# Fold phase of a sharded layer: the three small products behind each power go from VectorE to GpSimd

### What does this kernel compute?

```python
q = jnp.einsum('bnd,de->bne', x, w_q)            # e = 2*H*KD = 2048 columns
mean = jnp.mean(q, axis=(0, 1))
var = jnp.var(q, axis=(0, 1))
q = (q - mean) * jax.lax.rsqrt(var + BN_EPS) * bn_gamma + bn_beta
q = q.reshape(b, n, 2, H, KD).transpose(2, 0, 1, 3, 4)
sim = jnp.einsum('pbnhd,hkpd->pbnhk', q, keys)   # 32 keys per head and half
sx, ix = jax.lax.top_k(sim[0], TOPK)
sy, iy = jax.lax.top_k(sim[1], TOPK)
...
```

### What does the change do?

GpSimd makes scale, scaled mean and shift of a group right behind that group's power, each waiting for the one before; VectorE keeps product, sum, guard and scaled keys, and the guard now stands right behind the sum. TensorE and ScalarE are untouched.

```diff
--- before.py
+++ after.py
@@ -1789,6 +1789,15 @@
             for k in range(G):
                 pool.wait_ge(ve_ready, k + 1)
                 nc.gpsimd.tensor_tensor(inv[:, span(k)], var_e[:, span(k)], w["mhalf"][:, span(k)], ALU.pow).then_inc(inv_ready, 1)
+                if k == 0:
+                    pool.wait_ge(vec_kept, 2)
+                pool.wait_ge(inv_ready, k + 1)
+                nc.gpsimd.tensor_tensor(scale[:, span(k)], gT[:, span(k)], inv[:, span(k)], MUL).then_inc(scale_ready, 1)
+                pool.wait_ge(mean_ready, k + 1)
+                pool.wait_ge(scale_ready, 2 * k + 1)
+                nc.gpsimd.tensor_tensor(mean_s[:, span(k)], mean[:, span(k)], scale[:, span(k)], MUL).then_inc(scale_ready, 1)
+                pool.wait_ge(scale_ready, 2 * k + 2)
+                nc.gpsimd.tensor_tensor(shift[:, span(k)], bT[:, span(k)], mean_s[:, span(k)], SUB).then_inc(shift_ready, 1)
 
         @block.scalar
         def _(act):
@@ -1875,36 +1884,19 @@
                 dve.wait_ge(var_ready, k + 1)
                 V.tensor_scalar(var_e[:, span(k)], var[:, span(k)], 0.0, EPS_BN, MAX, ADD).then_inc(ve_ready, 1)
 
-            def scales(k):
-                if k == 0:
-                    dve.wait_ge(vec_kept, 2)
-                dve.wait_ge(inv_ready, k + 1)
-                V.tensor_tensor(scale[:, span(k)], gT[:, span(k)], inv[:, span(k)], MUL).then_inc(scale_ready, 1)
-
             def scaled_keys(k):
                 g, m = groups[k]
                 dve.wait_ge(scale_ready, 2 * k + 1)
                 V.tensor_tensor(keysS[:, span(k), :], keysT[:, g % PH:g % PH + m, :, g // PH], bc(scale[:, span(k)], 2, NK), MUL).then_inc(keys_ready, 1)
-                dve.wait_ge(mean_ready, k + 1)
-                V.tensor_tensor(mean_s[:, span(k)], mean[:, span(k)], scale[:, span(k)], MUL).then_inc(scale_ready, 1)
-
-            def shifts(k):
-                dve.wait_ge(scale_ready, 2 * k + 2)
-                V.tensor_tensor(shift[:, span(k)], bT[:, span(k)], mean_s[:, span(k)], SUB).then_inc(shift_ready, 1)
 
             for it in range(G + 3):
                 if inside(it, G):
                     product(it)
-                if inside(it - 3, G):
-                    scales(it - 3)
                 if inside(it - 1, G):
                     variance(it - 1)
+                    guard(it - 1)
                 if inside(it - 3, G):
                     scaled_keys(it - 3)
-                if inside(it - 1, G):
-                    guard(it - 1)
-                if inside(it - 3, G):
-                    shifts(it - 3)
             dve.wait_ge(w_ready, 1)
             V.tensor_copy(w["wkey"][:], pw[:].rearrange("p g k -> p (g k)"))
 
```

### What does the profiler show before the change?

How to read it: one execution, slowest core, us unless ns; L and a number is a source line. 1 busy time by engine, 2 the same in 40 slices (tenths; PEclk the granted TensorE clock), 3 DMA queues, 4 the chain that set the end, 5 groups by cost and what they waited for, 6 DMA issues and landing times. The chain is left out here.

```text
span 667.8 us, 12500 instructions; the slowest of 8 cores (662.8 to 667.8 us)
## 1 busy us (share of the span) xinstructions
PE 578.4 (87%) x3964; PEld 451.4 (68%) x3964; DVE 523.5 (78%) x1465; ACT 383.4 (57%) x755; POOL 480.9 (72%) x605
## 2 busy tenths in 40 slices
PE   5999999999998999999999999868888877837577
PEld 4765655666655787778877777668877776415567
DVE  3777877777776889888888888845999985589954
ACT  3585576767755565665565665648999742123331
POOL 3357666666565889999999998953899984357760
PEclk9999999999999799999999999989999997555565
DMA  8300000000002101111240111010111110000000
GB/s 226 84 2 1 2 0 2 2 0 1 2 0 66 35 32 36 36 61 33 53 155 33 32 64 33 11 39 1 33 49 48 49 32 1 0 0 2 6 5 9
DMA packets 15041, 21.37 MB, mean 32 GB/s; under 512 B 2384, under 2 KB 9600, under 8 KB 14848
## 3 DMA queue, kind: packets, MB, share of 16 engines
q1 hardware_dynamic: 14976, 20.58, 10.2%
HBM read 20.12 MB, written 0.39 MB: 31 GB/s over the span
## 5 line engine op out<-in xcount | busy, mean ns | idle before, releaser
L1092 POOL TENSOR_TENSOR qry_weigh<-qry_qf,qry_ksb 128x512 f32<-128x512 f32 x64 | 94.2, 1472 | 0.7 <-issue 0.5
L1141 ACT ACTIVATE qry_qf<-qry_qf 128x512 f32<-128x512 f32 x64 | 40.2, 629 | 86.0 <-DVE qry_qf L1018 86.0
L537 POOL TENSOR_TENSOR key_half<-key_sq 128x256 f32<-128x256 f32 x64 | 46.9, 732 | 58.6 <-ACT key_sq L782 58.5
L1253 PEld LDWEIGHTS mid_O<-w_G,qry_qnT 128*128 128x128 f32 x512 | 61.5, 191 | 5.6 <-ACT qry_qnT L1166 3.2
L1253 PE MATMUL mid_O<-w_G,qry_qnT 128*128 128x128 f32 x512 | 62.9, 276 | 1.6 <-ACT qry_qnT L1166 1.5
L1096 POOL TENSOR_TENSOR qry_wsum<-qry_weigh 128x256 f32<-128x256 f32 x64 | 60.7, 948 | 5.0
L673 PE MATMUL mid_E<-key_arg,w_h 128*128 128x512 f32 x128 | 60.0, 592 | 0.0
L1084 POOL TENSOR_TENSOR qry_shift<-qry_sq 128x256 f32<-128x256 f32 x64 | 48.5, 759 | 15.0 <-ACT qry_sq L1135 14.9
L380 DVE TENSOR_REDUCE key_rmax<-mid_D 128x1 f32<-128x512 f32 x64 | 43.8, 685 | 18.6 <-PE mid_D L91 18.6
L1030 DVE SCALAR_TENSOR_TENSOR qry_qn<-qry_qf,qry_den 128x1024 f32<-128x1024 f32 x32 | 50.8, 1586 | 1.1
L397 DVE TENSOR_TENSOR key_arg<-mid_D,key_diag 128x512 f32<-128x512 f32 x64 | 44.2, 691 | 2.2
(11 more groups left out here) (308 smaller groups left out, 1751.6 us busy)
## 6 DMA issues: line engine op xcount, KB each, us to landing
qry_ksb<-ks_rows SPq DMA_DIRECT2D x16, 512.0 KB, 3.9
ffn_rows<-mod_rows SPq DMA_DIRECT2D x16, 256.0 KB, 3.2
w_wq<-in_L_ffn_w_q SPq DMA_DIRECT2D x1, 1024.0 KB, 12.0
w_x<-in_L_attn_x SPq DMA_DIRECT2D x1, 768.0 KB, 10.9
w_G<-in_L_attn_Wk SPq DMA_DIRECT2D x1, 512.0 KB, 3.5
w_G<-in_L_attn_Wq SPq DMA_DIRECT2D x1, 512.0 KB, 7.3
w_G<-in_L_attn_Wv SPq DMA_DIRECT2D x1, 512.0 KB, 10.1
w_G<-in_L_attn_Wo SPq DMA_DIRECT2D x1, 512.0 KB, 11.7
```

The source lines that it names most:

```text
L537: nc.gpsimd.tensor_tensor(half[:, u, :, :], heads[:, :, 0:DH // 2], heads[:, :, DH // 2:DH], ADD).then_inc(sq_halved, 1)
L1092: nc.gpsimd.tensor_tensor(weigh[:, cols], qf[:, n % 3, cols], ksb[:, b % 2, cols], MUL).then_inc(weighed, 1)
L1253: last = nc.tensor.matmul(pO[:, 0, 0:D], qnT[:, p, :], kv[:, b, p, :], start=(p == 0), stop=(p == PAIRS - 1))
```

### How fast was the old version?

| | us |
|---|---|
| time, median of 3 runs | 669.09 (668.4 to 669.42) |
| the profiled execution, its own time | 669.62 |
| its span, slowest core (7) | 667.8 |
| spans of all cores | 662.8 to 667.8 |
| PE / DVE / ACT / POOL busy | 578.4 / 523.5 / 383.4 / 480.9 |
| fold phase, first `pc` matmul to end of `bkey` | 559.13 to 574.25 |

### What did the forecast say?

GpSimd was to set the fold phase's pace: from 563.26, four groups of 1.69 us and one of 1.54, then the last power, scale, keys and matmuls, end near 573.65, 1.8 us later; 670.9 us predicted, range 669.6 to 672.3.

### What happened to the run time?

The edit hardly moved the run time (+0.41%).

| | before | after |
|---|---|---|
| median time, all runs of both (us) | 668.87 | 670.76 |
| ratio after / before | | 1.0041, 95% interval 1.0024 to 1.0057 |
| first power to first shift matmul, core 7 / mean of 8 cores (us) | 8.50 / 8.63 | 10.73 / 10.73 |
| that stretch, lowest and highest core | 7.93 to 9.11 | 10.73 to 10.75 |
| first scores matmul of the experts phase to the end, mean of 8 cores | 93.31 | 92.89 |

The kernel became 0.41% slower; on 668.87 us that is 2.7 us (1.6 to 3.8). In the traces the stretch of the fold phase from the first power to the first shift matmul grew by 10.73 - 8.63 = 2.10 us and the experts phase shrank by 0.42 us, together 1.7 us, inside the interval at its lower end.

A forecast was written before the change was run, and what follows sets the result against it.

The forecast's parts named there:

- forecast of a slowdown: Whole kernel: 670.9 us predicted, against 669.1 us if the time stays; chance of slower 0.60.
- The fold phase ends on TensorE, with the last scaled keys waiting 1 us for it: Fold phase before the change: last scaled keys at 570.12, last 16 matmuls end at 571.83, last group waits about 1 us.
- A group of three costs GpSimd 1.69 us: Fold phase on GpSimd: power 0.85 us plus three small operations of 0.28 us each, about 1.69 us.
- VectorE's three operations are worth nothing: Fold phase: VectorE loses three small operations per group; no gain credited once GpSimd sets the pace.
- The last four matmuls take 0.19 us each: End of fold phase on TensorE: 3.03 / 16 = 0.19 us per matmul, four ending near 573.65.
- The clock is at 0.50 there already, so no further loss from it: End of fold phase: clock already at 0.50 before the change, so no further loss expected from it.
- forecast growth of 1.8 us: End of fold phase: last matmuls end near 573.65, 1.8 us behind the 571.83 before the change.

### Why the forecast of a slowdown was right, and which terms were off

**The main cause.** In the fold phase, where each of six groups of columns gets its variance to the power -1/2 (the power) and then scale, scaled mean and shift, GpSimd went from an engine with slack to the one that sets the pace. Each group now costs it a power (0.85 us, 0.70 for two blocks) and three small operations, each waiting for the one before and about 0.27 us long with its gap: 1.70 to 1.77 us a group of three, against 1.3 to 1.44 us in which VectorE did the whole of its share before. The next power stands behind them, though its input has long been there. The stretch from the first power to the first of the matmuls over the shifts, which is in the path to the end, grew from a mean of 8.63 us to 10.73 us. Three runs show it. With the same load put on GpSimd alone, and VectorE left as it was, the stretch is 10.32 us and the kernel 0.31% slower (0.19 to 0.42%). With one more small operation a group on GpSimd it is 12.10 us, 0.27 us for each of the five that stand ahead of the sixth scale; its time, 0.33% above the kernel before, doesn't part it from the changed kernel. With the same work but all powers and scales first it is 9.39 us, and the time is that of the kernel before within 0.16%.

**"The fold phase ends on TensorE, with the last scaled keys waiting 1 us for it": right before the change for most cores, but the wait was 0.6 us in core 7.** From the end of the last scaled keys (570.12) to the first shift matmul (571.76) it took 1.63 us; in the changed kernel, where the last four matmuls start at once, 1.05 us. The cores differ: in core 4, whose clock was at 1.00 until then, the shift matmuls came 0.69 us behind the keys and there was hardly a wait; in cores 2, 3 and 6 they came 2.2 us behind. This slack is one of two that keep GpSimd's added time from showing in full. The other is GpSimd's own idle time. Fifteen small operations stand ahead of the sixth power and add 4.4 us there; 1.6 us of it fill pauses that GpSimd had between its powers, so the sixth power starts 2.7 us later (8.45 us behind the first instead of 5.72). Of the 2.8 us by which the last scaled keys are then late, core 7's wait for TensorE takes 0.6, and the stretch grows by 2.2 us.

**"A group of three costs GpSimd 1.69 us": right, a little low.** The power starts are 563.01, 564.78, 566.51, 568.06, 569.76 and 571.46; the sixth comes 8.45 us behind the first, where the forecast had 8.30. A like operation in another phase (0.20 us with 0.08 us idle) was a fair price for it. The Trainium skill, page "GPSIMD Engine Reference", section 4.1 on engine selection, sends elementwise work on tiles to VectorE and puts GpSimd at about half its speed for two inputs. The trace agrees on the direction; at 128x3 elements the ratio is smaller, 0.194 us against 0.155 us for the same product, and the loss lies in the queue behind the operation, not in that difference.

**"VectorE's three operations are worth nothing": right.** VectorE waits 3.6 us for scales, so whatever it saves goes into waiting; putting its old order back left the stretch at 10.82 us.

**"The last four matmuls take 0.19 us each": the mis-sized term.** The 0.19 us was the mean of 16 matmuls that straddled a fall of the clock. Core 7 of the changed kernel runs six of them in 0.85 us (0.14 each) while the granted clock is 1.00, and six in 1.49 us (0.25 each) once it is at 0.50:

```profile
566.44 0.85 PE L1846 MATMUL fold_pw<-fold_keysS,w_wqT 128*128 128x32 f32 x6
...
569.53 1.49 PE L1846 MATMUL fold_pw<-fold_keysS,w_wqT 128*128 128x32 f32 x6 [1.06 <-DVE fold_keysS L1890]
```

So four take 1.0 us and not 0.76. This and the 0.15 us above, less about 0.05 us by which the last scale and keys were quicker than forecast, make the stretch 10.73 us where the forecast came to 10.39.

**"The clock is at 0.50 there already, so no further loss from it": right for the changed kernel, but the time before the change depended on the clock.** The stretch before the change was the longer, the earlier the core's clock fell from 1.00 to 0.50 (2.4 to 1.2 GHz), since its end was TensorE's work. Five of the eight cores before the change:

| core | clock at 0.50 from (us behind the first power) | stretch (us) |
|---|---|---|
| 4 | 7.8 | 7.93 |
| 0 | 6.5 | 8.44 |
| 7 | 6.4 | 8.50 |
| 3 | 5.6 | 9.02 |
| 2 | 5.1 | 9.11 |

In the changed kernel the clock also fell, between 5.0 and 6.5 us behind the first power, and all cores have 10.73 to 10.75 us: where GpSimd sets the pace, the clock no longer shows, save in the last four matmuls. Core 7, from which the forecast was made, had an 8.50 near the mean, by luck; the cores' growth ranges from 1.6 to 2.8 us.

**What the forecast left out.** The experts phase got shorter by 0.42 us (93.31 to 92.89), though neither its code nor its data changed. So that the forecast growth of 1.8 us is close to the 1.7 us of the traces is in part luck: it put the growth of the stretch too low (2.1 us as a mean, 2.2 on core 7), and the shorter experts phase made up for it. And the new order on VectorE does have a price: with all three operations back on VectorE, but in that order, the kernel is 0.27% slower than before (0.17 to 0.38%), the stretch 10.51 us. In the changed kernel this price is hidden behind GpSimd; so undoing the move without undoing the order would have looked as if the move had cost almost nothing (10.51 us against 10.73).

**Does it add up?** Growth of the stretch plus change of the experts phase, as means of 8 cores, against the measured ratio (a us is 0.15% of the time):

| kernel | stretch | experts | sum, us | sum, % | measured, % (interval) |
|---|---|---|---|---|---|
| changed | +2.10 | -0.42 | +1.68 | 0.25 | 0.41 (0.24 to 0.57) |
| only the load on GpSimd | +1.69 | -0.15 | +1.54 | 0.23 | 0.31 (0.19 to 0.42) |
| changed, old VectorE order | +2.19 | -0.43 | +1.76 | 0.26 | 0.23 (0.08 to 0.38) |
| one more on GpSimd | +3.47 | -0.57 | +2.90 | 0.43 | 0.33 (0.21 to 0.46) |
| powers and scales first | +0.76 | -0.49 | +0.27 | 0.04 | 0.05 (-0.06 to 0.16) |
| only the scale on GpSimd | +0.93 | -0.47 | +0.46 | 0.07 | -0.01 (-0.12 to 0.09) |
| all on VectorE, new order | +1.88 | +0.04 | +1.92 | 0.29 | 0.27 (0.17 to 0.38) |

All seven sums lie in their intervals. The phases ahead of the fold vary more between cores than these terms and aren't in the sums.

### What carries over to other kernels?

Before moving work to an engine that is idle on average, add it to that engine's cycle in the stretch at hand and compare with the cycle of the engine that sets the pace: here 0.85 us became 1.7 us against 1.4. If it has to go there, put what the critical chain wants next (the power and the scale) ahead of what only the end wants (mean and shift); that alone was worth 1.3 of 2.1 us. And take a price per instruction from a row that lies wholly at one clock level, not from a mean across the fall.

### What did the runs show of the hardware that was not expected?

- **Back-to-back dependence on VectorE costs about 0.11 us.** Operations on 128x3 elements start 0.08 us ahead of the end of the one before if they don't need it, 0.03 us behind it if they do. Three such pairs a group made 1.80 us out of 1.44.
- **The experts phase moved by up to 0.57 us with edits to the fold phase alone.** Its mean over the cores is 93.31 us before and 93.35 us with all three operations on VectorE in the new order, 93.16 us with VectorE untouched and the load on GpSimd, and 92.74 to 92.89 us in the five kernels in which the scale is no longer on VectorE. One place where it shows is a product on GpSimd, `exp_prod`, three of which stand in the phase. In core 7 before the change (all three together, then the second in its surroundings):

```profile
L2151 POOL TENSOR_TENSOR exp_prod<-exp_wsum,w_act_e 128x1024 f32<-128x1024 f32 x3 | 7.2, 2404 | 0.7 <-issue 0.4
```

```profile
628.37 2.34 POOL L2148 TENSOR_TENSOR exp_wsum<-exp_wsum,exp_wlow 128x1024 f32<-128x1024 f32 x1
...
631.02 2.90 DVE L2069 TENSOR_TENSOR exp_wb<-exp_oneb,exp_pairs 128x512 f16<-128x512 f16 x2
631.13 2.52 POOL L2151 TENSOR_TENSOR exp_prod<-exp_wsum,w_act_e 128x1024 f32<-128x1024 f32 x1 [0.42 <-issue]
```

and after it:

```profile
L2143 POOL TENSOR_TENSOR exp_prod<-exp_wsum,w_act_e 128x1024 f32<-128x1024 f32 x3 | 7.0, 2347 | 0.4
```

```profile
632.91 2.35 POOL L2143 TENSOR_TENSOR exp_prod<-exp_wsum,w_act_e 128x1024 f32<-128x1024 f32 x1
633.09 2.89 DVE L2061 TENSOR_TENSOR exp_wb<-exp_oneb,exp_pairs 128x512 f16<-128x512 f16 x2
```

The two cases differ in which engine is first. Before the change VectorE's first `exp_wb` (0.43 us) starts 0.11 us ahead of `exp_prod`, which stands 0.42 us behind its predecessor and lasts 2.52 us; after it `exp_prod` is first, 0.13 us behind its predecessor and 2.35 us long, and the like `exp_wb` lasts 2.45 us, until `exp_prod` is over. That is 0.46 us for GpSimd. In each of the three kernels in which VectorE makes the scale, one of the three `exp_prod` meets the first case in every core (0.42 to 0.44 us before it), and none does in the five others. It isn't the whole of the experts phase's change, as the kernel with the load alone on GpSimd has this gap too and yet 93.16 us. Why an edit to the fold phase moves the two engines against each other is open; no run was made for it.
- **The cores of one run differ in when their clock falls.** It fell from 1.00 to 0.50 between 5.0 and 7.8 us behind the first power across all kernels and cores; before the change alone the cores have 5.1 to 7.8 us. What sets it was not tried.
